# One stage of a four-layer convolution kernel: the first k and v projections on four row tiles instead of the whole array

## The chip, the cores and the metric

The kernel runs on all eight cores of one Trainium2 chip. Each core takes one image of the batch of eight; the cores exchange nothing. The metric is device time in microseconds (us), that of the slowest core. TensorE is called PE in rows, its weight loads PEld, VectorE DVE, ScalarE ACT, GpSimd POOL, and SP is the engine whose queue issues nearly all transfers.

## The reference

The input is x of shape (8, 32, 128, 128). Four layers stand one behind the other, each added to its own input after a normalization of every channel over the image:

```
x = x + L0(gn(x))
x = x + L1(gn(x))
x = x + L2(gn(x))
x = x + L3(gn(x))
```

Only L0, an attention in the frequency domain, is touched:

```
q  = depthwise3x3(conv1x1(x, q_w))
kv = depthwise7x7(conv1x1(x, kv_w))            # 32 -> 64 channels
k, v = kv[:, :32], kv[:, 32:]
out = ifft2(fft2(q in 8x8 patches) * fft2(k in 8x8 patches))
out = layernorm over channels(out) * ln_w + ln_b
out = conv1x1(out * v, proj_w) + proj_b
```

## The kernel before, in words

On a core the 128 rows of the image lie as four bands (BLK = 4) of 32 channels on the 128 partitions: partition 32g + c holds channel c of band g. All data are 32-bit floats.

Layer 0 is done as matmuls with tables. A 7x7 depthwise convolution and the transform of an 8x8 patch are linear in the 16x16 pixels around the patch, so each channel has a table that does both. `make_tq` (L600) and `make_tk` (L615) build the tables for q and k with 16 and 32 matmuls in PSUM banks 5, 6, 7, 4 in turn; VectorE copies them to SBUF (L1403, L1408), and for q ScalarE copies a part once more (L1103). The table for v comes from memory.

The data side are "windows": for each 8x8 block of pixels the value of k and v on the pixels as partitions. A matmul with a piece of the normalized image as stationary operand (128 partitions = 4 bands x 32 channels, 128 columns = pixels) and the 1x1 weights as moving operand does the 1x1 convolution and this transposition in one. The weights are block-diagonal over the four bands, 128 columns of one half (`cc`) of the channels of k and v; three quarters of the block are zeros. The image is worked in two halves of rows, `half`, and the channels in two halves, `cc`; a pair is a part, and `window_jobs` lists the jobs of each part. A job of kind KV is four such matmuls (L640) for one piece `i` into one bank, which ScalarE copies out with one instruction of 128x512 (L1034). A job SIDE is three matmuls (L644) and three small copies (L1038). A job Q (part with cc = 0 only) is four matmuls with 100 columns (L651) and one copy (L1041). Half 0 has for each cc six KV jobs and one SIDE job, and eight Q jobs.

`patch_conv` (32 matmuls with tables of k and v, L682, then 8 or 16 with the table of q, L693 and L698) multiplies windows by tables. There are eight in half 0: `STEP_ORDER` gives four for cc = 0, then four for cc = 1; of each four the last two use "odd" windows, copies of the even ones shifted by DMA (`odd_windows`, L515 and L518). ScalarE copies the results out (L1056, L1060), VectorE multiplies them (`product`, L1325), and from the third on the q matmuls of a patch convolution wait for the product of two before (`spec_ready`), since both use the same bank.

Every engine has its own fixed order, written by hand, and semaphores between them. PE: tables for q, all jobs of part (0, 0), tables for k, then the patch convolutions, with window jobs of later parts in the gaps behind them. `BETWEEN` sets these gaps: jobs of part (0, 1) in the first three, jobs of half 1 in the other five. The window jobs take banks 0 to 3 in turn, so a job can be filled while the one before is emptied.

```
kv = [(KV, i, mg) for mg in range(2) for i in NEW_PIECES[half]]
BETWEEN = spread(FIRST_JOB[0, 1], END_JOB[0, 1], STEPS - 1) + ...
windows(0, END_JOB[0, 0])
make_tk()
```

VectorE, behind its copies of the tables for k, does the scale factors of the batch norms (`batch_norms`, L1236 to L1248, small instructions, some of them in turn with GpSimd) and only then the first product. GpSimd cuts the strips that the Q jobs read (`cut_q`, L1677, L1681, signal `qs_edge`). SP's queue issues the odd windows of part (0, 0), three reloads of x (`x_rows`, L523), the odd windows of part (0, 1), five more reloads, and later transfers.

Of the kernel before, what the change touches and what calls it, by code (L numbers as in the profile page):

```python
# [11 lines left out]
P = 128  # L12

BLK = P // C
# [59 lines left out]
FIRST_JOB = {part: min(n for n, (p, _) in enumerate(JOBS) if p == part) for part in PARTS}  # L74
END_JOB = {part: 1 + max(n for n, (p, _) in enumerate(JOBS) if p == part) for part in PARTS}
# [25 lines left out]
ODD_Q = END_JOB[1, 0] - NQP // NWP  # L101
BETWEEN = spread(FIRST_JOB[0, 1], END_JOB[0, 1], STEPS - 1) + spread(FIRST_JOB[1, 0], ODD_Q, STEPS) + [(ODD_Q, END_JOB[1, 0])]
NB = BANK // C
# [25 lines left out]
def columns(parts):  # L129
    at, out = 0, {}  # L130
    for name, n in parts:
# [8 lines left out]

DATA, N_DATA = columns([("wkv", 2 * P), ("wq", P), ("proj", BLK * C), ("alpha", EXPERTS), ("ln_w", C), ("ln_b", C)]
                       + [(v, 1) for v in VECS])
# [10 lines left out]
GNB = 4  # L153
TABLE_BANKS = (5, 6, 7, 4)
K_BANKS = TABLE_BANKS + (5, 4, 6, 7)

# [10 lines left out]
def build(nc, bands_in, rows_in, data_in, const_in, late_data_in, late_const_in, ktoep_in, qtoep_in, vtab_in, experts_in, out):  # L167
    ctx = ExitStack()
    with ctx:
# [3 lines left out]
        def sem(name):  # L173
            return ctx.enter_context(nc.semaphore(name))
# [51 lines left out]
        cw["l3a"], cw["l3b"] = conv_w(l3w[:, 0:CW]), conv_w(l3w[:, CW:2 * CW])  # L226
        wkv, wq = d("wkv").rearrange("p (s n) -> p s n", s=2), d("wq")
        w3, proj = d("w3"), d("proj").rearrange("p (g o) -> p g o", g=BLK)
# [59 lines left out]
        def by_pixel(bank):  # L288
# [34 lines left out]
            sem(n) for n in ("xn_pad", "xn_act", "xn_dve", "xn_upper", "xn_lower", "xn_pool", "qs_pool", "qs_edge"))  # L323
        win_full, win_ev = sem("win_full"), sem("win_ev")
        odd_land = {part: sem("odd_land%d%d" % part) for part in PARTS}
        kv_full, q_full, k_ev, spec_ready, v_ev = (sem(n) for n in ("kv_full", "q_full", "k_ev", "spec_ready", "v_ev"))
# [91 lines left out]
        def slot(i, cc):  # L418

            return SLOTS // 2 * cc + min(i, N_PIECES - 1 - i)  # L420

        def slot_pair(half, cc, h):

            a, b = sorted((slot(2 * half + h, cc), slot(2 * half + h + 1, cc)))
            return slice(a, b + 1)
# [64 lines left out]
        def _(sp):  # L490
# [33 lines left out]

            odd_windows((0, 0))

# [46 lines left out]
        def _(pe):  # L573
# [29 lines left out]

            def make_tk():

                pe.wait_ge(ktoep_land, 16)
                for n in range(TK):
                    h, i = n // (TK // 2), n % (TK // 2)
                    if h == 0:
                        pe.wait_ge(tq_ev, i + 1)  # L610
                        pe.wait_ge(tq_swap, i + 1)
# [16 lines left out]
            def window_job(n):  # L628
# [3 lines left out]
                bank = ps[:, JOB_BANK[n], :]  # L632
                if jobs_in_bank(JOB_BANK[n], n):
                    pe.wait_ge(win_ev, jobs_in_bank(JOB_BANK[n], n))
# [20 lines left out]
            def windows(first, end):  # L655
                for n in range(first, end):
                    window_job(n)

            def patch_conv(n):

# [8 lines left out]
                if odd:  # L669
                    pe.wait_ge(odd_land[part], 32 * len(NEW_PIECES[half]))  # L670
                    if half == 1:
                        pe.wait_ge(odd_land[0, cc], 32 * len(NEW_PIECES[0]))
                else:
                    pe.wait_ge(win_ev, FIRST_JOB[part] + N_KV[part])
# [343 lines left out]
        def _(act):  # L1018
# [26 lines left out]
            def windows(first, end):  # L1045
                for n in range(first, end):
                    window_job(n)

            def patch_conv(n):
                half, cc, step = STEP_ORDER[n]  # L1050
# [181 lines left out]
        def _(dve):  # L1232
# [167 lines left out]
            for n, bank in enumerate(TABLE_BANKS):  # L1400
                c0 = BANK // NF * n
                dve.wait_ge(tq_full, n + 1)
                nc.vector.tensor_copy(tqv[0:MQ, c0:c0 + BANK // NF, 0:NF], ps[0:MQ, bank, :].rearrange("p (c m) -> p c m", m=NF)).then_inc(tq_ev, 1)  # L1403
            for n in range(TK):
                h, i = n // (TK // 2), n % (TK // 2)
# [631 lines left out]
```

## Time and profile before

| what | value |
|---|---|
| time, median of 3 runs | 310.59 us (310.23 to 310.63) |
| the profiled execution | 310.72 us |
| its span, slowest core | 308.9 us (the eight: 307.4 to 308.9) |
| PE busy | 297.3 us, 96% |
| DVE, ACT, POOL busy | 204.7, 146.7, 129.5 us |
| granted clock of PE | 0.998 to 1.000 on every core |

The span runs from the first to the last instruction of a core; the execution's time holds some 1.8 us around it. The page gives busy time by engine and, in 40 slices of the span, a digit for the busy share; the chain of waits follows the last instruction back to what released it, and so tells which engine sets the end at each moment. The trace keeps two records for every matmul of 32-bit data (12 matmuls of the program are x24 in the rows), and counts here are of records where a row is read, of matmuls where the program is.

### The profile page before, as it was taken

How to read it: one execution, taken by the hardware profiler on the slowest of the kernel's cores; microseconds unless marked ns; L12 is line 12 of the kernel's file. 1: busy time of each engine (PE TensorE's matmuls, PEld its weight loads, DVE VectorE, ACT ScalarE, POOL GpSimd, SP SyncE). 2: the span in 40 equal slices, each digit the busy share in tenths (PEclk: the TensorE clock that was granted, in tenths of full speed). 3: DMA queues.
4: the chain of work that ended last, by engine and by line, in shares of the span. 5: the costliest groups of instructions: out<-in, count | busy, mean ns of one | idle time of the engine just before them, and what ended most of it. 6: DMA issues, size and time to landing. Idle time of an engine off the chain costs nothing.

```text
span 308.9 us, 10045 instructions; the slowest of 8 cores (307.4 to 308.9 us)
## 1 busy us (share of the span) xinstructions
PE 297.3 (96%) x4366; PEld 202.3 (65%) x4366; DVE 204.7 (66%) x385; ACT 146.7 (47%) x275; POOL 129.5 (42%) x171
## 2 busy tenths in 40 slices
PE   8989999999999998899999999999999999899995
PEld 3589999999599893767873423335433334478694
DVE  2650568244696679785107809966999799897565
ACT  1076159788568582476342045200875300474841
POOL 2091077574943467273001052000900485692463
PEclk9999999999999999999999999999999999999999
DMA  6999603933343009304420004700036200037633
GB/s 177 287 332 317 163 2 107 230 111 103 77 117 82 4 2 284 79 4 96 98 67 2 0 0 97 177 11 0 3 78 142 65 0 2 2 80 183 161 137 138
DMA packets 11212, 31.04 MB, mean 100 GB/s; under 512 B 1856, under 2 KB 3392, under 8 KB 10592
## 3 DMA queue, kind: packets, MB, share of 16 engines
q1 hardware_dynamic: 11120, 30.27, 36.7%
q8 instruction: 34, 0.56, 0.8%
q0 software_dynamic: 48, 0.13, 0.1%
q14 instruction: 10, 0.08, 0.1%
HBM read 12.92 MB, written 2.10 MB: 49 GB/s over the span
## 4 chain that ended last, share of the span: by engine, by line
PE 69%; DVE 13%; issue 6%; DMA 4%; ACT 2%; SPq 2%; POOL 2%; POOLq 0%; ACTq 0%; DVEq 0%
PE ps L767 21%; PE ps L682 10%; PE ps L782 7%; PE ps L640 6%; PE ps L651 5%; PE ps L806 4%; DMA arena<-q_toeplitz 3%; DVE xs L1553 3%; PE ps L615 2%; PE ps L698 2%; PE ps L706 2%; DVE xs L1562 1%; PE ps L900 1%; PE ps L693 1%; PE ps L792 1%
## 5 line engine op out<-in xcount | busy, mean ns | idle before, releaser
L767 PE MATMUL ps<-arena 128*32 128x512 f32 (+3 forms) x840 | 84.4, 556 | 0.4 <-DMA arena<-arena 0.3
L767 PEld LDWEIGHTS ps<-arena 128*32 128x32 f32 x840 | 32.0, 108 | 50.2 <-issue 47.2
L682 PE MATMUL ps<-arena,tv 128*64 128x64 f32 x512 | 33.0, 223 | 0.0
L682 PE MATMUL ps<-arena,tk 128*64 128x64 f32 x512 | 33.0, 223 | 0.0
L682 PEld LDWEIGHTS ps<-arena,tk 128*64 128x64 f32 x512 | 31.2, 138 | 1.5 <-issue 0.4
L682 PEld LDWEIGHTS ps<-arena,tv 128*64 128x64 f32 x512 | 31.3, 138 | 1.1 <-issue 1.1
L1056 ACT ACTIVATE arena<-ps 64x512 f32<-64x512 f32 (+1 forms) x40 | 23.5, 588 | 17.4 <-PE ps L682 16.9
L1325 DVE TENSOR_TENSOR arena<-ps,arena 64x256 f32<-64x256 f32 x32 | 13.5, 422 | 15.7 <-ACT arena L1056 15.4
L1794 POOL TENSOR_TENSOR xs<-xs,arena 128x256 f32<-128x256 f32 x16 | 13.9, 897 | 22.6 <-DVE xs L1553 22.6
L577 PE MATMUL ps<-tk 128*128 128x512 f32 (+1 forms) x42 | 21.6, 652 | 1.5 <-DVE tk L1381 1.5
L1027 ACT ACTIVATE arena<-xs,small 128x512 f32<-128x512 f32 (+2 forms) x18 | 12.1, 756 | 22.1 <-DVE small L1291 22.1
L1652 POOL TENSOR_TENSOR small<-small,const 128x1 f32<-128x1 f32 x4 | 2.2, 562 | 48.0 <-DVE small L1287 48.0
L806 PE MATMUL ps<-arena,tq 128*32 128x256 f32 (+1 forms) x256 | 22.0, 380 | 0.0
L806 PE MATMUL ps<-arena,l3w 128*32 128x256 f32 (+1 forms) x256 | 22.0, 380 | 0.0
L782 PE MATMUL ps<-arena 128*32 128x192 f32 (+4 forms) x432 | 20.6, 352 | 0.4 <-DVE arena L1301 0.4
L640 PE MATMUL ps<-data,arena 128*128 128x128 f32 x160 | 20.4, 279 | 0.4 <-ACT arena L1038 0.4
L1706 POOL TENSOR_TENSOR arena<-arena,data 128x256 f32<-128x256 f32 x16 | 11.6, 724 | 21.5 <-ACT arena L1060 21.5
L640 PEld LDWEIGHTS ps<-data,arena 128*128 128x128 f32 x160 | 18.7, 192 | 1.7 <-issue 0.8
L782 PEld LDWEIGHTS ps<-arena 128*32 128x32 f32 x432 | 16.3, 111 | 5.1 <-issue 1.2
L1195 ACT ACTIVATE arena<-xs,small 128x512 f32<-128x512 f32 (+2 forms) x9 | 6.5, 759 | 23.4 <-DVE small L1291 23.4
L1829 POOL TENSOR_TENSOR arena<-arena 128x512 f32<-128x512 f32 x8 | 9.8, 1236 | 14.0 <-ACT arena L1228 14.0
L1670 POOL TENSOR_SCALAR arena<-xs,small 64x512 f32<-64x512 f32 (+2 forms) x18 | 15.1, 852 | 0.7 <-DVE small L1291 0.6
(174 smaller groups left out, 606.5 us busy)
## 6 DMA issues: line engine op xcount, KB each, us to landing
arena<-arena SPq DMA_DIRECT2D x32, 132.0 KB, 2.4
arena<-arena SPq DMA_DIRECT2D x16, 196.0 KB, 3.0
arena<-arena SPq DMA_DIRECT2D x10, 288.0 KB, 5.0
arena<-arena SPq DMA_DIRECT2D x10, 287.0 KB, 5.1
arena<-k_toeplitz SPq DMA_DIRECT2D x1, 2048.0 KB, 16.4
tv<-v_table SPq DMA_DIRECT2D x2, 1024.0 KB, 21.2
xs<-x_rows SPq DMA_DIRECT2D x8, 256.0 KB, 3.7
arena<-arena SPq DMA_DIRECT2D x16, 119.0 KB, 2.3
```

Source lines behind the costliest of these rows:

```text
L577: nc.tensor.matmul(ps[:, bank, 0:cols], rows[:, 0:P], rows[:, 0:cols], start=True, stop=True)
L640: last = nc.tensor.matmul(bank.rearrange("p (c j g) -> p c j g", j=WJ, g=BLK)[:, :, m, :], xn_flat[:, i, at:at + P], wkv[:, cc], start=Tru ...
L651: last = nc.tensor.matmul(bank[0:MQ].rearrange("p (c j g) -> p c j g", j=WJ, g=BLK)[:, :, m, :], qs[:, j, y0:y0 + WINQ, :].rearrange("p y ...
L682: last = nc.tensor.matmul(ps[NF * v:NF * (v + 1), b, c:BANK:NCH], t[:, h, ch0 + c, :], kvt[:, slot_pair(half, cc, h), odd, v, ch0 - CC * c ...
L767: last = nc.tensor.matmul(ps[C * r:C * (r + 1), n if bank is None else bank, W * q.start:W * q.stop], w[:, r, dx, :], buf[:, q0 + q.start: ...
L782: last = nc.tensor.matmul(o, w[:, r, dx, :], eighths(buf[:, q0 + q.start:q0 + q.stop, x0:x0 + W])[:, :, :, s0:s1], start=(dx == 0), stop=( ...
L806: last = nc.tensor.matmul(ps[C * r:C * (r + 1), bank, W * q.start + par:W * q.stop:2], table, buf[:, q0 + q.start:q0 + q.stop, x0:x0 + W - ...
L1027: nc.scalar.activation(nin[0][:, q0:q1, LEFT:LEFT + W], xq[:, q0:q1, :], ACT.Identity, bias=nmr, scale=rstd).then_inc(nin_a, 1)
L1056: last = nc.scalar.activation(spec[to:to + p1 - p0, :, sub, ch0:ch0 + NCH], bank[p0:p1], ACT.Copy)
L1325: last = nc.vector.tensor_tensor(part, bank[NF * s:NF * (s + 1)], part, ALU.mult)
L1670: nc.gpsimd.tensor_scalar(nin[1][0:64, q0:q1, LEFT:LEFT + W], xq[0:64, q0:q1, :], rstd[0:64, :], nmr[0:64, :], ALU.mult, ALU.add).then_inc ...
L1794: last = nc.gpsimd.tensor_tensor(x, x, e[:, :, 2 * par:2 * par + W // 2], ALU.add)
```

## The change

In half 0 the window jobs of kind KV and SIDE are dropped, for both cc. In their place stand seven "first jobs" (`FIRST_KV`), each for both channel halves at once: three with the first half of the pixels of a piece, one for the sides, three with the second half. A first job takes the bands apart: for each block of pixels four matmuls, one for each band `g`, with a stationary operand of 32 partitions x 128 columns and a moving operand of 64 columns (new weights `wkv_rows`, the plain 32 x 64 matrix, once per band), each into its own bank 0 to 3. A full job is 16 matmuls, the side job 12.

A first job uses all four of those banks, so it waits until the one before is emptied. ScalarE empties jobs 0, 4, 5 and 6, two instructions of 128x512 each; VectorE empties 1 and 2 likewise and 3 (sides) with three of 128x256. The instructions read across the four banks, innermost over the bands. The Q jobs of half 0 move to banks 5, 6, 7, 4, where the tables are made, and stand in pairs between the first jobs; the last two first jobs stand between pieces of `make_tk`. Parts (0, 1) have no jobs left, so the first three gaps behind patch convolutions are empty. The odd windows of half 0 are copied for both cc by one pair of DMAs per piece, twice as large, and SP's queue now issues all eight reloads of x in a row.

```diff
     kv.insert(len(NEW_PIECES[half]), (SIDE, NEW_PIECES[half], None))
+    if half == 0:
+        kv = []
...
-JOB_BANK = [n % WINDOW_BANKS if p != PARTS[-1] else LAST_BANKS[n - FIRST_JOB[PARTS[-1]]] for n, (p, _) in enumerate(JOBS)]
+TABLE_BANKS = (5, 6, 7, 4)
+JOB_BANK = [TABLE_BANKS[n % 4] if p[0] == 0 else n % WINDOW_BANKS if p != PARTS[-1] else LAST_BANKS[n - FIRST_JOB[PARTS[-1]]]
+            for n, (p, _) in enumerate(JOBS)]
...
+FIRST_KV = [(i, mg) for i in NEW_PIECES[0] for mg in range(1)] + [None] + [(i, 1) for i in NEW_PIECES[0]]
+FIRST_KV_DVE = 1, 2, 3
...
+        def first_banks(cc):
+
+            return ps[:, 0:BLK, 0:WJ * 2 * C].rearrange("p g (m s k) -> p s k m g", m=WJ, s=2)[:, cc]
...
+            def first_odd_windows():
+
+                sp.wait_ge(first_ev_dve, len(FIRST_KV_DVE))
+                for at, i in enumerate(NEW_PIECES[0]):
+                    a = slot(i, 0)
+                    even, odd = (kvt_flat[:, a:a + SLOTS // 2 + 1:SLOTS // 2, e] for e in range(2))
+                    sp.wait_ge(first_ev_act, first_kv_ev(FIRST_KV.index((i, 1)))[1])
+                    sp.dma_start(odd[0:NF], even[NF:P]).then_inc(odd_land[0, 0], 16)
+                    sp.dma_start(odd[NF:P, :, 0:C * NE - BLK], even[0:NF, :, BLK:]).then_inc(odd_land[0, 0], 16)
...
-            odd_windows((0, 0))
+            first_odd_windows()
...
-            odd_windows((0, 1))
...
+                if half == 0 and n < len(TABLE_BANKS):
+                    pe.wait_ge(tq_ev, n + 1)
+                    pe.wait_ge(tq_swap, n + 1)
+                elif jobs_in_bank(JOB_BANK[n], n):
...
+            def first_job(j):
+
+                if j:
+                    on_dve, on_act = first_kv_ev(j - 1)
+                    if j - 1 in FIRST_KV_DVE:
+                        pe.wait_ge(first_ev_dve, on_dve)
+                    else:
+                        pe.wait_ge(first_ev_act, on_act)
...
+                for at, (i, m) in enumerate(blocks):
+                    for g in range(BLK):
+                        last = nc.tensor.matmul(ps[:, g, 2 * C * at:2 * C * (at + 1)], xn_flat[C * g:C * (g + 1), i, P * m:P * (m + 1)],
+                                                wkv_rows[C * g:C * (g + 1), :], start=True, stop=True)
+                last.then_inc(first_full, 1)
...
-            windows(0, END_JOB[0, 0])
-            make_tk()
+            for j in range(5):
+                first_job(j)
+                if j < 4:
+                    windows(2 * j, 2 * j + 2)
+            for j in range(2):
+                make_tk(2 * j, 2 * j + 2)
+                first_job(5 + j)
+            make_tk(4, TK)
...
+                for cc in range(2):
+                    last = nc.scalar.activation(first_windows(i, cc, mg), first_banks(cc), ACT.Copy)
+                last.then_inc(first_ev_act, 1)
...
+            first_job(0)
             windows(0, END_JOB[0, 0])
+            for j in range(4, len(FIRST_KV)):
+                first_job(j)
...
+            for j in FIRST_KV_DVE:
+                dve.wait_ge(first_full, j + 1)
```

PE, from the last tables for q (L600, L638) to the first patch convolution (L682, L746). Before, with the KV jobs at L640, the sides at L644, the Q jobs at L651 and the tables for k at L615:

```order
L600 MATMUL ps<-arena 100x128 x16
L640 MATMUL ps<-data,arena 128x32x4 x12
L644 MATMUL ps<-data,arena 128x128 x3
L640 MATMUL ps<-data,arena 128x32x4 x12
L651 MATMUL ps<-data,arena 100x32x4 x32
L615 MATMUL ps<-arena 128x128 x32
```

Now, with the first jobs at L716, the Q jobs at L691 and the tables for k at L652 (from the second first job on):

```order
L716 MATMUL ps<-data,arena 128x64 x16
L691 MATMUL ps<-data,arena 100x32x4 x8
L716 MATMUL ps<-data,arena 128x64 x16
L691 MATMUL ps<-data,arena 100x32x4 x8
L716 MATMUL ps<-data,arena 128x64 x12
L691 MATMUL ps<-data,arena 100x32x4 x8
L716 MATMUL ps<-data,arena 128x64 x16
L652 MATMUL ps<-arena 128x128 x8
L716 MATMUL ps<-data,arena 128x64 x16
L652 MATMUL ps<-arena 128x128 x8
L716 MATMUL ps<-data,arena 128x64 x16
L652 MATMUL ps<-arena 128x128 x16
```

Ahead of these stand the first first job and the first two Q jobs. 108 matmuls with 32 rows have taken the place of 27 whole ones here and of 27 in the gaps, and there are seven blocks of them where there was one.

PE, the third gap behind a patch convolution. Before, with what the instructions wait for:

```order
L693 MATMUL ps<-arena,tq 64x64 [waits win_ev,spec_ready]
L693 MATMUL ps<-arena,tq 64x64 x7
L640 MATMUL ps<-data,arena 128x32x4 [waits win_ev]
L640 MATMUL ps<-data,arena 128x32x4 x3
L640 MATMUL ps<-data,arena 128x32x4 [waits win_ev]
L640 MATMUL ps<-data,arena 128x32x4 x3
L640 MATMUL ps<-data,arena 128x32x4 [waits win_ev]
L640 MATMUL ps<-data,arena 128x32x4 x3
L682 MATMUL ps<-arena,tk 64x64 [waits odd_land00,v_ev,k_ev]
```

Now:

```order
L757 MATMUL ps<-arena,tq 64x64 [waits win_ev,spec_ready]
L757 MATMUL ps<-arena,tq 64x64 x7
L746 MATMUL ps<-arena,tk 64x64 [waits odd_land00,v_ev,k_ev]
L746 MATMUL ps<-arena,tv 64x64
L746 MATMUL ps<-arena,tk 64x64
```

The three jobs are gone, and the wait of the q matmuls for `spec_ready` stays. In the same way two KV jobs left the first gap, and one KV and the SIDE job the second.

DVE, from the copies of the tables for q to the first product. Before:

```order
L1403 COPY tq<-ps 100x8x64 [waits tq_full] x4
L1408 COPY tk<-ps 128x512 [waits tk_full] x8
L1236 TENSOR_SCALAR small<-data 128x1 [waits data_land]
L1236 TENSOR_SCALAR small<-data 128x1 x3
L1240 TENSOR_TENSOR small<-data,small 128x1 [waits bn_pow]
L1240 TENSOR_TENSOR small<-data,small 128x1 x3
L1242 TENSOR_TENSOR small<-data 128x1 x2
L1244 TENSOR_SCALAR small<-data 128x1 x2
L1248 SCALAR_TENSOR_TENSOR small<-small,data 128x1 [waits bn_done]
L1248 SCALAR_TENSOR_TENSOR small<-small,data 128x1 x3
L1325 TENSOR_TENSOR arena<-ps,arena 64x2x32x4 [waits k_ev,q_full]
```

Now:

```order
L1484 COPY tq<-ps 100x8x64 [waits tq_full] x4
L1493 COPY arena<-ps 128x32x16 [waits first_full]
L1493 COPY arena<-ps 128x32x16
L1493 COPY arena<-ps 128x32x16 [waits first_full]
L1493 COPY arena<-ps 128x32x16
L1489 COPY arena<-ps 128x2x32x4 [waits first_full]
L1489 COPY arena<-ps 128x2x32x4 x2
L1499 COPY tk<-ps 128x512 [waits tk_full] x8
```

Seven copies have come in ahead of the tables for k; what follows them, down to the first product, is as before.

## Rows read from the trace of the kernel before

**Rows 1.** The page: span and instructions, busy time by engine (share of the span).
```profile
span 308.9 us, 10045 instructions; the slowest of 8 cores (307.4 to 308.9 us)
PE 297.3 (96%) x4366; PEld 202.3 (65%) x4366; DVE 204.7 (66%) x385; ACT 146.7 (47%) x275; POOL 129.5 (42%) x171
```

**Rows 2.** The chain of waits: start us, length us, engine and line; first jobs to patch convolutions.
```profile
18.92 2.68 PE ps L640 x24
21.60 0.67 PE ps L644 x6
22.27 2.68 PE ps L640 x24
24.95 6.99 PE ps L651 x64
31.94 7.30 PE ps L615 x64
39.24 2.02 PE ps L682 x64
41.25 0.47 PE ps L693 x16
41.72 1.98 PE ps L640 x16
...
46.18 1.09 PE ps L640 x8
47.27 0.67 PE ps L644 x6
...
49.96 0.50 PE ps L693 x16
50.46 2.88 PE ps L640 x24
53.34 2.02 PE ps L682 x64
```

**Rows 3.** The chain of waits, later: a patch convolution behind another, and a 3x3 convolution.
```profile
89.09 1.87 PE ps L682 x64
...
157.17 2.58 PE ps L767 x24
```

**Rows 4.** The timeline of PE (start, length, instruction, form out<-in, count, idle before).
```profile
118.79 1.08 PE L706 MATMUL ps<-arena,const 128*64 128x512 f32 x4 [0.96 <-DVE xs L1368]
119.80 3.70 PE L748 MATMUL ps<-xs,const 128*128 128x512 f32 x8
```

**Rows 5.** The timeline of POOL: the strips for the Q jobs.
```profile
15.45 4.78 POOL L1677 TENSOR_SCALAR arena<-xs,small 128x162 f32<-128x162 f32 x3 [0.30 <-DVE small L1291]
20.29 0.23 POOL L1681 MEMSET arena<- 32x160 f32 x1
```

**Rows 6.** The timeline of ACT: last copy of tables for q, first two window jobs.
```profile
19.88 0.39 ACT L1103 ACTIVATE tq<-ps 100x256 f32<-100x256 f32 x1 [0.21 <-DVE tq L1403]
20.16 1.18 ACT L1034 ACTIVATE arena<-ps 128x512 f32<-128x512 f32 x2
```

**Rows 7.** The timeline of DVE: tables for q and k, batch norms, first two products.
```profile
17.44 2.40 DVE L1403 COPY tq<-ps 100x512 f32<-100x512 f32 x4
...
39.28 0.69 DVE L1408 COPY tk<-ps 128x512 f32<-128x512 f32 x1 [0.20 <-PE ps L615]
39.88 0.33 DVE L1236 TENSOR_SCALAR small<-data 128x1 f32<-128x1 f32 x4
...
43.12 3.23 DVE L1242 TENSOR_TENSOR small<-data 128x1 f32<-128x1 f32 x2
...
48.00 3.48 DVE L1325 TENSOR_TENSOR arena<-ps,arena 64x256 f32<-64x256 f32 x8
```

**Rows 8.** Transfers issued from 22 to 36 us: count, KB each, median us to landing.
```profile
arena<-arena SPq DMA_DIRECT2D x3, 288.0 KB, 8.5
```

**Rows 9.** By stretch: length, busy PE PEld DVE ACT POOL, granted clock, DMA share, GB/s.
```profile
40.00:43.00 3.00, 3.00 (x72) 2.93 (x68) 0.70 (x7) 1.68 (x3) 2.64 (x6) 1.00 0.03 5
...
118.00:120.00 2.00, 1.21 (x5) 0.43 (x6) 1.97 (x5) 0.01 (x1) 1.26 (x1) 1.00 0.97 286
```

More of the change, by code:

```diff
@@ L69, in window_jobs @@
     kv.insert(len(NEW_PIECES[half]), (SIDE, NEW_PIECES[half], None))
+    if half == 0:
+        kv = []
     return kv + [(Q, row, wg) for wg in range(NQP // NWP) for row in range(2)] if cc == 0 else kv
 JOBS = [(part, job) for part in PARTS for job in window_jobs(*part)]
-FIRST_JOB = {part: min(n for n, (p, _) in enumerate(JOBS) if p == part) for part in PARTS}
-END_JOB = {part: 1 + max(n for n, (p, _) in enumerate(JOBS) if p == part) for part in PARTS}
+END_JOB = {part: sum(p <= part for p, _ in JOBS) for part in PARTS}
+FIRST_JOB = {part: END_JOB[part] - sum(p == part for p, _ in JOBS) for part in PARTS}
 N_KV = {part: sum(p == part and job[0] != Q for p, job in JOBS) for part in PARTS}
 LAST_BANKS = 4, 5, 6, 7, 6
-JOB_BANK = [n % WINDOW_BANKS if p != PARTS[-1] else LAST_BANKS[n - FIRST_JOB[PARTS[-1]]] for n, (p, _) in enumerate(JOBS)]
+TABLE_BANKS = (5, 6, 7, 4)
+JOB_BANK = [TABLE_BANKS[n % 4] if p[0] == 0 else n % WINDOW_BANKS if p != PARTS[-1] else LAST_BANKS[n - FIRST_JOB[PARTS[-1]]]
+            for n, (p, _) in enumerate(JOBS)]
 N_JOBS = len(JOBS)
@@ L101, with first_kv_ev @@
 ODD_Q = END_JOB[1, 0] - NQP // NWP
+FIRST_KV = [(i, mg) for i in NEW_PIECES[0] for mg in range(1)] + [None] + [(i, 1) for i in NEW_PIECES[0]]
+FIRST_KV_DVE = 1, 2, 3
+def first_kv_ev(j):
+    return sum(n in FIRST_KV_DVE for n in range(j + 1)), sum(n not in FIRST_KV_DVE for n in range(j + 1))
 BETWEEN = spread(FIRST_JOB[0, 1], END_JOB[0, 1], STEPS - 1) + spread(FIRST_JOB[1, 0], ODD_Q, STEPS) + [(ODD_Q, END_JOB[1, 0])]
@@ L139 @@
         "bn1_g", "bn1_b", "bn1_m", "bn1_v", "bn2_g", "bn2_b", "bn2_m", "bn2_v"]
-DATA, N_DATA = columns([("wkv", 2 * P), ("wq", P), ("proj", BLK * C), ("alpha", EXPERTS), ("ln_w", C), ("ln_b", C)]
+DATA, N_DATA = columns([("wkv", 2 * P), ("wkv_rows", 2 * C), ("wq", P), ("proj", BLK * C), ("alpha", EXPERTS), ("ln_w", C), ("ln_b", C)]
                        + [(v, 1) for v in VECS])
@@ L153 @@
 GNB = 4
-TABLE_BANKS = (5, 6, 7, 4)
 K_BANKS = TABLE_BANKS + (5, 4, 6, 7)
@@ L420, in slot, with first_windows, first_side_windows, first_side_banks @@
             return SLOTS // 2 * cc + min(i, N_PIECES - 1 - i)
+        def first_windows(i, cc, mg):
+            return kvt[:, slot(i, cc), 0, :, :, NWP * mg:NWP * (mg + 1)].rearrange("p v c (m g) -> p (v c) m g", g=BLK)
+        def first_banks(cc):
+            return ps[:, 0:BLK, 0:WJ * 2 * C].rearrange("p g (m s k) -> p s k m g", m=WJ, s=2)[:, cc]
+        def first_side_windows(i):
+            return kvt[:, slot(i, 0):slot(i, 1) + 1:SLOTS // 2, 0, :, :, NEO:].rearrange("p s v c g -> p s (v c) g")
+        def first_side_banks(at):
+            return ps[:, 0:BLK, 2 * C * at:2 * C * (at + 1)].rearrange("p g (s k) -> p s k g", s=2)
         def slot_pair(half, cc, h):
@@ L602, in make_tq, with make_tk @@
                     last.then_inc(tq_full, 1)
-            def make_tk():
+            def make_tk(first, end):
                 pe.wait_ge(ktoep_land, 16)
-                for n in range(TK):
+                for n in range(first, end):
                     h, i = n // (TK // 2), n % (TK // 2)
                     if h == 0:
-                        pe.wait_ge(tq_ev, i + 1)
-                        pe.wait_ge(tq_swap, i + 1)
+                        pe.wait_ge(win_ev, jobs_in_bank(K_BANKS[n], END_JOB[0, 0]))
                     else:
@@ L657, in windows @@
                     window_job(n)
+            def first_job(j):
[5 more added lines that the diff above has]
+                        pe.wait_ge(first_ev_act, on_act)
+                if FIRST_KV[j] is None:
+                    blocks = [(i, NM) for i in sorted(NEW_PIECES[0])]
+                else:
+                    i, mg = FIRST_KV[j]
+                    if mg == 0:
+                        xn_ready(i)
+                    blocks = [(i, WJ * mg + m) for m in range(WJ)]
+                for at, (i, m) in enumerate(blocks):
[3 more added lines that the diff above has]
+                last.then_inc(first_full, 1)
             def patch_conv(n):
@@ L669, in patch_conv @@
                 if odd:
-                    pe.wait_ge(odd_land[part], 32 * len(NEW_PIECES[half]))
+                    pe.wait_ge(odd_land[0, 0], 32 * len(NEW_PIECES[0]))
                     if half == 1:
-                        pe.wait_ge(odd_land[0, cc], 32 * len(NEW_PIECES[0]))
+                        pe.wait_ge(odd_land[part], 32 * len(NEW_PIECES[1]))
+                elif half == 0:
+                    pe.wait_ge(first_ev_dve, len(FIRST_KV_DVE))
+                    pe.wait_ge(first_ev_act, len(FIRST_KV) - len(FIRST_KV_DVE))
                 else:
@@ L1403, in _ @@
                 nc.vector.tensor_copy(tqv[0:MQ, c0:c0 + BANK // NF, 0:NF], ps[0:MQ, bank, :].rearrange("p (c m) -> p c m", m=NF)).then_inc(tq_ev, 1)
+            for j in FIRST_KV_DVE:
+                dve.wait_ge(first_full, j + 1)
+                if FIRST_KV[j] is None:
+                    for at, i in enumerate(sorted(NEW_PIECES[0])):
+                        last = nc.vector.tensor_copy(first_side_windows(i), first_side_banks(at))
+                else:
+                    i, mg = FIRST_KV[j]
+                    for cc in range(2):
+                        last = nc.vector.tensor_copy(first_windows(i, cc, mg), first_banks(cc))
+                last.then_inc(first_ev_dve, 1)
             for n in range(TK):
@@ L1987 @@
     put("wkv", wkv.reshape(P, 2, BLK, 2, CC).transpose(0, 3, 1, 4, 2))
+    put("wkv_rows", np.tile(kv.T.reshape(C, 2, 2, CC).transpose(0, 2, 1, 3).reshape(C, 2 * C), (BLK, 1)))
     put("wq", block_diagonal(a["L0_conv_q_w"][:, :, 0, 0].T).reshape(P, BLK, C).transpose(0, 2, 1))
```

7 lines of the change are left out of this document (5 added, 2 removed).

## The prediction

> **What bounds the kernel now.** I read the page first: TensorE is busy 96% of the span, the next engine 66% [rows 1]. So I went to the chain of waits between 17 and 60 us. There every piece is a TensorE piece, each beginning where the one before ends, from the first window job at 18.92 through the tables for k to the patch convolutions [rows 2]. In this stretch a microsecond of matmuls taken away is a microsecond gained, unless something else has then become the last to arrive. So the third view is the timelines of the other engines, to see how late they are where TensorE would come earlier. The sum below is made against the profiled execution, 310.72 us (span 308.9), which lies 0.13 above the median of 310.59.
>
> **What the change removes.** In front of the patch convolutions 2.68 + 0.67 + 2.68 = 6.03 us of KV and SIDE jobs, part (0, 0) [rows 2]. In the first three gaps 1.98 us, 1.09 + 0.67 us and 2.88 us, part (0, 1) [rows 2]. Each gap costs a little more: a patch convolution behind window jobs takes 2.02 us, one behind another 1.87 [rows 2, 3], so 0.15 for the way back into 64-column tiles.
>
> **What it adds on TensorE.** Six jobs of 32 records and one of 24, on four row tiles. A record of a whole-array matmul with 128 weight columns costs 2.68 / 24 = 0.112 us here [rows 2]. No row of this kernel shows a row tile. The nearest are column tiles: 24 records of the 3x3 convolution, 512 columns each on four column tiles, take 2.58 us, 0.43 for four [rows 3], while one record with 512 columns on the whole array takes 3.70 / 8 = 0.46 [rows 4]. Four column tiles thus work fully at once. I take the same for row tiles: four records, which load 128 weight columns each, in 0.112. A job is then 32 / 4 x 0.112 = 0.89, the sides 0.67, all seven 6 x 0.893 + 0.67 = 6.03 us. The bounds: all four at once (6.03), two at once (12.06), one behind the other (24.1).
>
> **Changing tiles.** 16 records of KV jobs behind a patch convolution take 1.98 instead of 16 x 0.1117 = 1.79, 8 take 1.09 instead of 0.89, 24 take 2.88 instead of 2.68 [rows 2]: going from 64-column tiles into 128 weight columns costs 0.20. The new order goes between whole array and row tiles 14 times, into and out of each of seven jobs. The price for row tiles is unseen; its bounds are 0 (weights loaded ahead, nothing drained) and 0.20, and I take 0.20, because the row tiles also load 128 columns. [...]
>
> **The front, step by step.** First job 0 starts at 18.92 and takes 0.20 + 0.89, to 20.01. The first Q jobs need the strips, which GpSimd finishes at 20.29 + 0.23 = 20.52 [rows 5]; before, they came at 24.95 and this was hidden. So TensorE waits to about 20.58, with 0.06 taken for the signal, and the wait swallows the change of tiles into job 0 and would swallow half a microsecond more. From there: Q jobs 6.99, tables for k 7.30 [rows 2], first jobs 1 to 6 at 6.03 - 0.89 = 5.14, and 13 changes x 0.20 = 2.6. The first patch convolution starts at 20.58 + 22.03 = 42.61 instead of 39.24: **3.37 us later**. The six microseconds removed in front have paid for the new jobs, and the changes of tiles and the wait are on top.
>
> **The emptying costs nothing, if it is as fast as before.** A first job waits for the emptying of the one before. In between stand two Q jobs, 2 x 0.87 + 0.20 = 1.95 us. Two copies of 128x512 take 1.18 us on ScalarE [rows 6] and about 1.29 on VectorE (0.69 for one, 0.60 more for the next) [rows 7]. ScalarE is free of the tables for q at 19.88 + 0.39 = 20.27 [rows 6], VectorE at 17.44 + 2.40 = 19.84 [rows 7], so neither is late for jobs 0 and 1. Jobs 4 and 5 have two tables for k behind them, 1.8 us, job 6 four.
>
> **Where the gaps' 6.6 us go.** The q matmuls of the third patch convolution wait for the first product. VectorE makes it behind its copies of the tables for k and the batch norms, among them 3.23 us for two tiny instructions; the first two products run from 48.00 to 51.48, so the first ends at 49.74 [rows 7]. Before, the q matmuls began at 49.96 and took 0.50 instead of 0.47 [rows 2]: they were already released by this product, with no slack. It ends 10.50 us behind the start of the first patch convolution, and VectorE's order from the last tables on is unchanged, so it moves with that start to 42.61 + 10.50 = 53.11. TensorE, with empty gaps, would be there at 42.61 + 2.02 + 0.47 + 1.87 + 0.47 + 1.87 = 49.3. It waits 3.8 us, and **the first two gaps gain nothing**. The third gains in full, 2.88 + 0.15 = 3.03 us: the second product ends 1.52 us behind the start of these q matmuls, the next q matmuls come 0.50 + 1.87 = 2.37 us behind. From there TensorE's order is the old one, with the same lags of the others.
>
> **What else moves, at nothing.** The odd windows of half 0 are six transfers twice as large. The last pair leaves when ScalarE has emptied job 6, at about 40; a pair half as large took 8.5 us to land in the full stretch of 22 to 36 us [rows 8], but from 40 us on the DMA engines stand at 0.03 [rows 9]. They are needed at 47.6, and harm only from 51.2 on, since that patch convolution waits for the product anyway. On SP's queue the reloads of x lose the six transfers that stood among them; their use is later. GpSimd's second cut of strips waits for fewer jobs, and still comes behind the batch norms. ScalarE loses nine copies in the gaps, none of which is in the chain [rows 2].
>
> **The sum.** +3.37 - 3.03 = +0.34: 310.72 + 0.34 = **311.1 us**. Against the median that is 0.15% slower, within the 0.2% (0.62 us) that a measurement of this kernel can just tell from no change.
>
> **The rivals.**
> 1. **Changes between row tiles and whole array are free, or cheap.** For it: weights of another row group may load beside running matmuls. Against it: both directions between column tiles cost, 0.20 and 0.15 [rows 2, 3]. Then 310.72 + 0.34 - 2.6 = 308.5; at half price 309.8, faster.
> 2. **Row tiles do not work all four at once** (slower). For it: no row shows them, and they feed from different partitions where column tiles share them. Two at once is 6.03 us more, less the 0.5 that the wait for the strips swallows: 316.6. One behind the other 18.1 more: 328.7. It decides from a round of 0.115 instead of 0.112. The Trainium skill, TensorE: Matmul & The Clock Gate, section Measured speedup vs the span model, gives 3.07 for four row tiles at 512 columns; by that the jobs would take 6.03 x 4 / 3.07 = 7.9 us and the kernel, as an estimate, 312.9.
> 3. **Reading across four banks is slow** (slower). The copies read four banks in turn, element by element; no row shows that. Up to about 0.9 us for a copy the Q jobs cover it. At twice the time, 2.5 us against 1.95, each of some five waits costs 0.65: 314.3. A copy quicker than before gains nothing, since nothing waits.
> 4. **The clock falls in the new idle stretch** (slower). The longest idle time of TensorE that I read behind 17 us is 0.96 [rows 4], and the granted clock is 1.00 even where TensorE works 1.21 of 2 us [rows 9]; the new stretch is 3.8 us of nothing. At 1.2 instead of 2.4 GHz the next q matmuls, patch convolution and gap, 0.50 + 1.87 + 0.47 + 1.98 = 4.8 us, would take up to 4.8 more; half of that gives 313.5.
>
> **How the numbers follow.** Forecast 0.40, and by itself 310.5 to 311.8. Rival 1 0.28, rival 2 0.15, rival 3 0.07, rival 4 0.10. Faster by over 0.2%: rival 1 but for its dearest part, 0.26, and 0.04 of the forecast's spread: 0.30. Within 0.2%: 0.24 of the forecast and 0.02 of rival 1: 0.26. Slower: 0.12 of the forecast, rivals 2 to 4: 0.44. Cases of both signs hold much of the chance, so the range reaches from rival 1 at its best, 308.3, to rival 3 at its dearest, 314.5, which takes in the milder half of rival 2 and most of rival 4; two row tiles at once or fewer, and the clock at its worst, are left out, about 0.13.
>
> **What would show it.** Right: a first job takes about 0.9 to 1.1 us in the chain and its four banks' matmuls start within some ns of each other; the first Q job waits for POOL's strips; the first patch convolution starts near 42.6; TensorE then idles for 3 to 4 us in the third patch convolution, ended by DVE's product, with the batch norms in the chain. Wrong: a first job of 1.8 us or more (rival 2); next matmuls of another tile shape with no added time (rival 1); first jobs that wait for ACT or DVE (rival 3); a granted clock under 1.00 from 53 us on (rival 4); or q matmuls that no longer wait for the product, with which the first two gaps would be gained too.

## The result, and the profile after

The changed kernel takes 319.13 us (median of 4 runs, 318.29 to 319.72), beside 310.58 for the kernel before on the same chip: ratio 1.0279, 95% interval 1.0264 to 1.0294, **slower by 8.55 us**. The forecast was 311.1, within 308.3 to 314.5.

The page, answering to [rows 1]: TensorE is no busier, it has stood still longer.

```profile
span 317.9 us, 10254 instructions; the slowest of 8 cores (312.9 to 317.9 us)
...
PE 297.8 (94%) x4474; PEld 200.4 (63%) x4474; DVE 206.1 (65%) x392; ACT 143.1 (45%) x265; POOL 127.6 (40%) x171
```

What TensorE waited for between 17 and 100 us on core 7, the slowest (engine, line, releaser: us, times, longest). In the trace of before only the last of these four stands in that stretch (there L640 for ACT L1038).

```profile
PE ps L746 <- DMA arena<-arena: 7.1, 1, 7.1
PE ps L691 <- POOL arena L1772: 1.8, 1, 1.8
PE ps L770 <- ACT arena L1111: 0.8, 1, 0.8
PE ps L680 <- ACT arena L1108: 0.4, 1, 0.4
```

The first is the third patch convolution, waiting for the odd windows. The chain of waits on core 0, where nothing was disturbed in front (start us, length us, piece):

```profile
36.70 0.61 SPq L543
37.31 0.04 issue
37.36 2.47 SPq L544
39.83 0.04 issue
39.87 2.30 SPq L543
42.18 0.04 issue
42.22 11.40 DMA arena<-arena
53.62 0.14 issue
53.76 3.60 PE ps L746 x64
57.36 0.47 PE ps L757 x16
57.83 1.87 PE ps L746 x64
```

SP's queue itself now needs 2.3 to 2.5 us for some issues, against 0.6 to 0.7 for the first ones; the DMA share is 1.02 to 1.03 there, from 38 to 42 us. The last transfer leaves at 42.22 and lands 11.40 later. The patch convolution behind it takes 3.60 us, the next one 1.87. What the two differ in is shown by the stretches of the same core (us, PE busy, granted clock, DMA share, GB/s):

```profile
42.00:47.00 5.00, 5.00 (x163) 1.00 1.04 222
47.00:50.00 3.00, 0.14 (x6) 1.00 1.05 219
50.00:51.00 1.00, 0.00 (x0) 0.65 0.98 192
51.00:52.00 1.00, 0.00 (x0) 0.50 0.90 191
52.00:54.00 2.00, 0.24 (x4) 0.50 0.77 185
54.00:56.00 2.00, 2.00 (x42) 0.50 0.06 18
```

TensorE does nothing from 47.1 us on; the granted clock falls to 0.50 (1.2 GHz) between 50 and 51 and is still there when the data have come. This is so on all eight cores. On two of them, 3 and 7, it also fell in front, behind the wait for GpSimd's strips (core 7):

```profile
20.00:24.00 4.00, 3.04 (x24) 0.74 0.96 313
24.00:28.00 4.00, 4.00 (x43) 0.50 0.96 322
```

The row tiles themselves are as forecast. The chain of core 0, with two Q jobs in each piece of L691, and two groups of copies behind first jobs, of ScalarE and of VectorE (timelines):

```profile
20.80 1.96 PE ps L691 x16
22.76 1.05 PE ps L716 x32
23.81 1.92 PE ps L691 x16
```

```profile
20.32 1.08 ACT L1124 ACTIVATE arena<-ps 128x512 f32<-128x512 f32 x2
```

```profile
23.87 1.29 DVE L1493 COPY arena<-ps 128x512 f32<-128x512 f32 x2 [3.87 <-PE ps L716]
```

### The profile page after: what moved, and what is told of

Its sections match the earlier page's. It is cut to its first block, busy times and chain, and to the rows that moved or that the text cites. A ratio compares the mean times of both kernels' runs of the same rounds, so it can differ in the third digit from the quotient of the medians.

```text
span 317.9 us, 10254 instructions; the slowest of 8 cores (312.9 to 317.9 us)
## 1 busy us (share of the span) xinstructions
PE 297.8 (94%) x4474; PEld 200.4 (63%) x4474; DVE 206.1 (65%) x392; ACT 143.1 (45%) x265; POOL 127.6 (40%) x171
## 4 chain that ended last, share of the span: by engine, by line
PE 75%; DMA 7%; DVE 5%; POOL 4%; ACT 3%; issue 3%; SPq 3%; POOLq 0%; ACTq 0%; DVEq 0%
PE ps L831 27%; PE ps L746 9%; PE ps L870 8%; PE ps L846 6%; PE ps L691 4%; DMA arena<-arena 4%; DMA xs<-x_bands 3%; PE ps L680 2%; PE ps L997 2%; PE ps L762 2%; PE ps L856 2%; PE ps L716 2%; PE ps L770 2%; POOL arena L1768 1%; PE ps L970 1%
## 5 line engine op out<-in xcount | busy, mean ns | idle before, releaser
L746 PE MATMUL ps<-arena,tk 128*64 128x64 f32 x512 | 34.9, 230 | 7.1 <-DMA arena<-arena 7.1
L746 PEld LDWEIGHTS ps<-arena,tk 128*64 128x64 f32 x512 | 33.3, 145 | 8.3 <-issue 7.5
L746 PE MATMUL ps<-arena,tv 128*64 128x64 f32 x512 | 34.9, 230 | 0.0
L746 PEld LDWEIGHTS ps<-arena,tv 128*64 128x64 f32 x512 | 33.3, 145 | 1.1 <-issue 1.1
L615 PE MATMUL ps<-tk 128*128 128x512 f32 (+1 forms) x42 | 21.3, 642 | 1.5 <-DVE tk L1462 1.5
L1885 POOL TENSOR_TENSOR xs<-xs,arena 128x256 f32<-128x256 f32 x16 | 12.2, 789 | 23.0 <-DVE xs L1644 23.0
L691 PE MATMUL ps<-data,arena 128*100 128x128 f32 x128 | 17.9, 302 | 1.8 <-POOL arena L1772 1.8
L691 PEld LDWEIGHTS ps<-data,arena 128*100 128x100 f32 x128 | 16.5, 187 | 2.3 <-DVE tq L1484 1.9
```

The costliest lines, as they stand in the source:

```text
L615: nc.tensor.matmul(ps[:, bank, 0:cols], rows[:, 0:P], rows[:, 0:cols], start=True, stop=True)
L691: last = nc.tensor.matmul(bank[0:MQ].rearrange("p (c j g) -> p c j g", j=WJ, g=BLK)[:, :, m, :], qs[:, j, y0:y0 + WINQ, :].rearrange("p y ...
L746: last = nc.tensor.matmul(ps[NF * v:NF * (v + 1), b, c:BANK:NCH], t[:, h, ch0 + c, :], kvt[:, slot_pair(half, cc, h), odd, v, ch0 - CC * c ...
L1885: last = nc.gpsimd.tensor_tensor(x, x, e[:, :, 2 * par:2 * par + W // 2], ALU.add)
```

## The experiments

Theory 1: the odd windows, twice the bytes in front of the third patch convolution, end the wait. Theory 2: the fall of the clock adds to it. The rival is the prediction's own: VectorE's product would end the wait at nearly the same time.

**1. Which arrives last?** `e1` sends the first channel half's odd windows first and waits for these alone; `e3` makes the product early instead (`batch_norms_rest` is `batch_norms` from its wait for `bn_pow` on).

```diff
-                for at, i in enumerate(NEW_PIECES[0]):
+                for cc in range(2):
+                    for i in NEW_PIECES[0]:
+                        even, odd = (kvt_flat[:, slot(i, cc), e] for e in range(2))
...
-                    sp.dma_start(odd[0:NF], even[NF:P]).then_inc(odd_land[0, 0], 16)
+                        sp.dma_start(odd[0:NF], even[NF:P]).then_inc(odd_land[0, cc], 16)
...
-                    pe.wait_ge(odd_land[0, 0], 32 * len(NEW_PIECES[0]))
+                    pe.wait_ge(odd_land[0, cc], 32 * len(NEW_PIECES[0]))
```

```diff
             for n in range(2 * STEPS):
                 product(n)
+                if n == 5:
+                    batch_norms_rest()
```

> The changed kernel at 319.1 us, with the odd windows of the first channel half sent first, in transfers of half the size, and only those waited for by the third patch convolution. Theory 1 (the size of the transfers ends the wait): the k and v matmuls of the third patch convolution start at about 48 us instead of 53 to 57, its q matmuls then wait for VectorE's product at about 53 to 54; 314 to 317 us. Theory 2 (the product would have ended the wait at nearly the same time anyway, and the rest is the clock): 318 to 320 us, and the granted clock falls in the idle stretch as before. Under both the clock may still fall between the two sets of matmuls.

> The changed kernel with the second part of VectorE's batch norms moved behind the sixth product, so that the first products come about 4 us earlier. Theory 1 (the transfers end the wait): no gain, 318.5 to 319.5 us, the third patch convolution still starts when the odd windows land. The prediction's theory (the product ends the wait): about 3.8 us less, 315 us.

Measured: `e1` 312.05 us, ratio 1.0044 (1.0015 to 1.0072), 7 us back, more than expected; `e3` 318.99, ratio 1.0268 (1.0213 to 1.0323), nothing. The transfers ended the wait. In `e1` the wait is now the forecast's (core 0):

```profile
PE ps L691 <- POOL arena L1772: 1.8, 1, 1.8
PE ps L757 <- DVE arena L1406: 1.4, 1, 1.4
```

TensorE waits 1.4 us for the product there, and stands 0.7 us more with nothing in the profile to wait for, where it waited 6.6 us on this core in the changed kernel. In that stretch the clock stays at 1.00 on seven of eight cores. In front it still fell on one, core 4, behind a wait of 1.8 us for the strips (0.63 from 20 to 24 us), and that core is the slowest.

**2. What does the clock cost?** Matmuls that nobody reads (`keep_warm`: bank, number, columns) fill the idle stretches. `e2` overfilled them: a filling matmul of 512 columns is two records and took 0.875 us (24 records in 10.50), twice what I had reckoned. `e5` and `e6` are the repair: two of 256 columns in front; in `e6` six of 512 more at the third patch convolution. `e7` is `e1` with the two in front.

```diff
+                if n == 2:
...
+                    keep_warm(0, 6)
                 if odd:
...
                 first_job(j)
+                if j == 0:
...
+                    keep_warm(TABLE_BANKS[0], 2, cols=256)
```

> The changed kernel with matmuls that nobody reads in its two idle stretches: six of 256 columns behind the first row-tile job, twelve of 512 columns in front of the third patch convolution. All waits stay. If the clock costs what the trace suggests (1.6 to 1.8 us at the third patch convolution, 0.6 in the pieces behind it, 1.7 to 2.6 in front on two of eight cores), the granted clock stays at 1.00 and the time is 314 to 317 us. If the fall of the clock is only a sign of the waits and costs nothing, 319 us.

> The changed kernel with two filling matmuls of 256 columns (0.93 us together) behind the first row-tile job, so that TensorE idles about 1 us in front of the first Q jobs instead of about 2. If that idle time is what makes the granted clock fall in front on some cores, it stays at 1.00 there on all eight, the slowest core comes down to what the others had, 313 to 314.5 us of span, and the time to 315 to 316.5 us. If it falls anyway, 319 us.

> The same with six filling matmuls of 512 columns more (5.25 us) in front of the third patch convolution, which fit into the wait for the odd windows this time. If the clock costs there what its rows say (1.5 us in the patch convolution, 0.3 to 0.8 behind it), the granted clock stays at 1.00 and the time is 312.5 to 314.5 us. If the fall there costs nothing that counts, as the kernel before: 315 to 316.5 us.

> The odd windows of the first channel half first, and the two filling matmuls in front; batch norms where they were. The product ends the wait at the third patch convolution: the sum of the prediction applies with the clock at 1.00 nearly throughout, 309 to 310.8 us. If the fall in front costs nothing, 312 us as without the filling.

Measured: `e2` 319.67, ratio 1.0281 (1.0244 to 1.0319): the clock is kept, but its filling at the third patch convolution runs to 59.38 us, past the landing of the data. `e5` 317.12, ratio 1.0215 (1.0196 to 1.0233): 2.0 us back, less than expected (315 to 316.5); the clock stays at 1.00 in front on all eight cores. `e6` 314.45, ratio 1.0139 (1.0122 to 1.0155): 2.7 us more, at the upper end of the expectation; the wait for the transfers remains, 2.7 us of it unfilled on the slowest core. Its stretches on core 0 end at full clock, where the changed kernel showed 0.50:

```profile
52.00:54.00 2.00, 0.97 (x32) 1.00 0.23 78
54.00:56.00 2.00, 2.00 (x77) 1.00 0.04 12
```

`e7` 311.82, ratio 1.0044 (1.0031 to 1.0056), a microsecond above its expectation: the clock fell to 0.68 to 0.75 between 50 and 54 us on four cores, on three of them behind 1.4 to 1.7 us of waiting for the product, on core 4 behind a stall of 1.9 us for which the profile names nothing.

So the 8.55 us part, by differences of medians, as 2.0 for the clock in front, 2.7 for the clock at the third patch convolution, 2.6 for the transfers' wait (`e6` to `e7`), and 1.2 that is left in `e7`; by the ratios they are 2.0, 2.4, 2.9 and 1.4. These are the steps of this order of mending: the third is net of the clock that falls in `e7`, so the split between clock and wait is not exact.

**3. Everything mended in half 0, and still no gain.** `e4` joins the split transfers and late batch norms with six filling matmuls of 256 columns, too many by 1.9 us; `e8` has two.

> The three together, without filling matmuls at the third patch convolution: first channel half's odd windows first, batch norms' second part late, six filling matmuls in front. Theory 1 and the clock together: neither transfers nor product are late by more than about 1 us, TensorE never idles more than 1 us behind 21 us, the clock stays at 1.00; the first three gaps are gained, 3.4 us lost in front and 6.6 to 7.1 gained: 306.5 to 308.5 us, below the kernel before. If the row tiles themselves cost more than their records show, 310 us or more.

> The same with the second part of the batch norms behind the sixth product as well: neither transfers, product nor clock end a wait of more than 1 us. The version with six filling matmuls in front took 311.3 us, of which 1.9 us were filling beyond the wait: 309.0 to 309.8 us, below the kernel before by 0.3 to 0.5%. If the product was no cost any more with the transfers split, the same as without this move.

Measured: `e4` 311.27, ratio 1.0019 (0.9994 to 1.0044), `e8` 310.41, ratio 1.0002 (0.9990 to 1.0014): the kernel before, once more. Both expectations were too hopeful. In `e8` two stalls of 0.7 and 0.9 us stand in the third and fourth patch convolution, and the inverse transforms (L770, L706 in the kernel before, from products back to pixels) wait for ScalarE:

```profile
PE ps L757 <- issue: 0.9, 1, 0.9
PE ps L770 <- ACT arena L1115: 0.8, 1, 0.8
```

**4. The banks.** That last wait is in every trace with the change's order of banks. Window jobs take banks by their number; the change has 14 numbered jobs fewer ahead of half 1, so all of half 1 moves by two banks, and the first inverse transform gets the bank of the last job in front of it. `e11` does only this to the kernel before (the diff); `e9` undoes it in `e8`, as all later versions do.

```diff
-JOB_BANK = [n % WINDOW_BANKS if p != PARTS[-1] else LAST_BANKS[n - FIRST_JOB[PARTS[-1]]] for n, (p, _) in enumerate(JOBS)]
+JOB_BANK = [(n + 2 * p[0]) % WINDOW_BANKS if p != PARTS[-1] else LAST_BANKS[n - FIRST_JOB[PARTS[-1]]] for n, (p, _) in enumerate(JOBS)]
```

> The kernel before with nothing but the banks of the window jobs of half 1 moved by two, as the change moves them. Theory: the inverse transforms wait for ScalarE by up to 0.8 us; 311.0 to 311.4 us, 0.2 to 0.3% slower than before. Rival: the stage behind has the slack, 310.4 to 310.7 us.

> The version with odd windows split, two filling matmuls and late batch norms, and with the window jobs of half 1 back in the banks that they had before (the new numbering of jobs had moved them by two). Theory: since the renumbering, the inverse transforms behind the eighth patch convolution wait 0.8 us for ScalarE, in every trace of the new order and in none of before; with the old banks this wait goes and the time is 309.4 to 309.9 us. Rival: ScalarE and VectorE take it back in the stage behind, 310.2 to 310.5 us.

Measured: `e11` 311.15, ratio 1.0033 (1.0016 to 1.0051), with the same wait new in its trace:

```profile
PE ps L706 <- ACT arena L1041: 0.8, 1, 0.8
```

`e9` 310.45, ratio 0.9999 (0.9979 to 1.0019): the wait is gone from its trace, the time is not. The renumbering costs about 1 us by itself; here something behind took it back.

**5. What takes it back?** `e10` is `e9` with the second channel half's odd windows sent only behind the third patch convolution's k and v. `e13` does without that wait and changes two orders instead: three reloads of x between the two sets of odd windows (first diff), and GpSimd's second strips ahead of its part of the batch norms (second diff). `e16` has the first alone; `e14` is `e13` without the late batch norms, `e15` is `e13` without the filling.

```diff
             for n in range(STEPS - 1):
                 x_rows(n)
+            first_odd_windows(1)
```

```diff
+            pool.wait_ge(win_full, END_JOB[0, 0])
+            cut_q(1)
             pool.wait_ge(bn_step, 1)
...
-            pool.wait_ge(win_full, END_JOB[0, 0])
-            cut_q(1)
```

> The same, and the odd windows of the second channel half are sent only when the third patch convolution's k and v are done. Theory: the two stalls of 0.7 and 0.9 us in the third and fourth patch convolution, in which TensorE waits for nothing that the profile shows, come from the full DMA engines; they go, and the time falls by up to 1.6 us against the version before it, to about 308 to 308.8. Rival: they stay, or the transfers then come late for the seventh patch convolution (needed at about 62 us, sent at about 50, 1.73 MB in some 8 us): same or slower.

> The version with the second channel half's odd windows late, and two changes of order: GpSimd cuts the second set of strips (which the reloads of x wait for) ahead of its part of the batch norms, and the first three reloads of x go out between the two sets of odd windows, as in the kernel before. Theory: the version before it was 2.8 us ahead at the inverse transforms (74.83 against 77.68) and lost all of it to GpSimd, which had waited 8.5 us for the reloads; now it keeps 1.5 to 3 us: 307.3 to 308.8 us. Rival: ScalarE and VectorE take it back behind 80 us whatever GpSimd does: 310 to 310.5 us.

> As the version with strips early, but GpSimd's order as it was: only the three reloads of x stand between the two sets of odd windows. They can leave from about 49.3 us, behind the strips; GpSimd's first bias then starts at about 53 instead of 60 and the stage behind is 1 to 2 us earlier, 308.5 to 309.8 us; but the second channel half's odd windows land at 62 to 63 us and may end a wait of up to 1 us at the seventh patch convolution.

> The same with the batch norms where they always stood. Theory: the four tiny instructions took 3.2 to 3.4 us because GpSimd cut strips at that time; with the strips cut early they take under 0.5 us, the product is not late, and the time is that of the version before it within 0.5 us. Rival: they are slow whatever GpSimd does, the product comes 2.5 to 3.5 us later and the time is 1 to 2 us more.

> As the version with strips early, without the two filling matmuls in front. If the clock falls in front on some cores as in the changed kernel, 1.5 to 2.5 us more in most runs, and a wider spread of runs; if it stays at 1.00, no difference.

Measured: `e10` 310.29, ratio 1.0001 (0.9993 to 1.0010). The two stalls are gone from their places, though four cores have one of 0.6 to 1.1 us in the seventh patch convolution instead. The inverse transforms start at 74.83 us on core 7, in the kernel before at 77.68 (core 6), and the end is where it was. Its chain has moved to GpSimd, which stood still until the first reload of x came (core 3):

```profile
54.29 6.00 DMA xs<-x_rows
60.29 0.09 issue
60.38 1.57 POOL xs L1827
...
80.47 1.27 POOL arena L1816
```

SP may send these reloads only when GpSimd has cut the second strips, 49.2 us here, and had the odd windows ahead of them. From there GpSimd's work on v and on the reloaded x follows without a gap up to the gating (the product of v with the normalized result) at 80.47. In the kernel before the gating starts at 80.64: the earlier stages had become free to end early, this one had not. `e13` 308.12, ratio 0.9913 (0.9894 to 0.9933), bears it out: the gating starts 3 us earlier, and the gain appears. GpSimd's timeline, the kernel before and then `e13`:

```profile
80.64 2.50 POOL L1714 TENSOR_TENSOR arena<-arena 128x512 f32<-128x512 f32 x2
```

```profile
77.66 2.50 POOL L1814 TENSOR_TENSOR arena<-arena 128x512 f32<-128x512 f32 x2
```

`e16`, with the reloads early but the strips late, is worse: 313.19, ratio 1.0064 (1.0037 to 1.0091). Its second odd windows end a wait of 3.2 us where I had allowed one, and the clock falls there to 0.50 as well.

```profile
PE ps L746 <- DMA arena<-arena: 3.2, 1, 3.2
```

**The best version is `e14`**, with the batch norms where they always were: 307.47 us, ratio 0.9895 (0.9875 to 0.9916), below both kernels. Its chain at the place of the former wait:

```profile
43.23 2.02 PE ps L746 x64
45.24 0.47 PE ps L757 x16
45.71 1.87 PE ps L746 x64
47.58 0.47 PE ps L757 x16
48.04 2.01 PE ps L746 x64
50.06 0.47 PE ps L757 x16
```

And the slow batch norms, first in the changed kernel, then in `e14` (VectorE's timeline):

```profile
48.98 3.35 DVE L1321 TENSOR_TENSOR small<-data,small 128x1 f32<-128x1 f32 x4 [2.29 <-POOL small L1826]
```

```profile
46.49 0.37 DVE L1325 TENSOR_TENSOR small<-data,small 128x1 f32<-128x1 f32 x4 [2.29 <-POOL small L1832]
```

The same four instructions take 3.35 us while GpSimd cuts strips (48.94 to 52.77) and 0.37 when it has cut them earlier. The Trainium skill, SBUF — State Buffer, section Who interferes with whom, says that a VectorE instruction with two SBUF inputs contends with a GpSimd instruction that reads SBUF. The trace agrees: the four have two such inputs, and GpSimd cuts the strips out of SBUF.

`e15`, without the filling: 309.26, ratio 0.9960 (0.9936 to 0.9985), with runs from 307.96 to 311.30. That is 1.1 us more than `e13`, where 1.5 to 2.5 had been expected. Core 5 waits 1.8 us for the strips and then shows this, core 0 of the same run stays at 1.00:

```profile
22.00:24.00 2.00, 2.00 (x17) 0.63 0.83 283
24.00:26.00 2.00, 2.00 (x33) 0.50 1.02 356
```

**6. Was the product a cost before?** `e12` is the kernel before with late batch norms.

> The kernel before with only the second part of the batch norms behind the sixth product. TensorE's chain there has no wait for VectorE, though no slack either: the same time, 310.3 to 310.8 us. If the product already cost the kernel before something, up to 0.5 us less.

Measured: 310.42, ratio 1.0002 (0.9993 to 1.0011). The early product is worth nothing where TensorE's chain has no wait for it, as the prediction read it.

## Why the prediction was wrong, step by step

- **Removed and added work: right.** A first job is 1.05 us in the chain, 0.83 for the sides. From the first Q job to the first patch convolution I summed 22.03 us; `e14` took 43.23 - 21.70 = 21.53. Rival 2 is out.
- **Changes of tiles: right in size.** A job with a change is 1.05, a pair of Q jobs 1.92, together 2.97 where the sum had 3.03 (1.09 and 1.94). A pair of Q jobs without a change was 6.99 / 4 = 1.75, so a change costs 0.17 where I took 0.20. Rival 1 is out.
- **The emptying: right.** 1.08 and 1.29 us for two copies across four banks. Rival 3 is out; by its own figures, 2.5 against 1.95, its price was 0.55 a wait and not 0.65.
- **The wait for the strips: right in kind, and mis-sized.** I gave it some half a microsecond; it was 1.6 on core 0 and 1.8 on core 7, because the first job ended earlier (at 19.21 on core 0, where I had 20.01). The larger miss is that I put only the wait in the sum: the clock fell behind it on two cores, and the slowest core is the time. That is 2.0 us (`e5`).
- **"What else moves, at nothing": wrong, and the step that failed.** I had the last pair leaving at about 40, which it began to do (39.87 and 42.22 on core 0), and let it land within 8.5 us or little more, from a pair half as large, because the engines had stood at 0.03 from 40 us on. But the kernel before had sent its odd windows from 23.8 us on; now that stretch is filled by the six transfers themselves. They are 3.53 MB (three of 576 KB and three of 574), and at the 222 GB/s of the row above that is, as an estimate, 15.9 us of full engines, whatever a single pair needs. On core 0 the DMA share is 0.50 from 34 to 36 us and 0.94 and more behind that, so the sum ends at about 51; from 49.84 on the first reloads of x leave and share the engines. The odd windows were needed at 47.1 there. They landed at 53.62, on the best core at 53.17 and on the slowest at 57.46, where I had put the harm at 51.2, and the patch convolution behind them, itself at the lower clock, came on top. The term that was missing is bytes by rate. The Trainium skill, DMA: Bandwidth & Descriptors, section Where 436 GB/s comes from, puts the bound of SBUF-to-SBUF transfers at 435 GB/s; the rows stay far below it, 192 to 222 with the share at 0.98 or more, so the sum goes by the measured rate.
- **Rival 4 was no rival but a consequence.** The clock fell in the idle stretch on every core, for some 2.7 us (`e5` to `e6`). I had priced it at up to 4.8 us for a stretch of 3.8, and given it 0.10 as if it excluded the forecast.
- **Where the gaps' time goes: the mechanism was there, hidden.** With transfers split (`e1`, `e7`) the product does end the wait. It released the q matmuls 52.13 - 42.94 = 9.2 us behind the start of the first patch convolution in `e7` (core 1), where I had 10.50.
- **Not in the prediction at all: the banks.** The renumbering costs 1.0 us by the ratio of `e11` (0.8 in its profile), a line of the diff that I read only as half 0's.
- **The sum.** The forecast was +0.34 us; with the banks' +1.0 that is +1.3, and `e7`, which mends transfers and front, stands at +1.4 by its ratio. That they agree is partly luck, since e7's clock falls and its product is earlier than forecast.

## What to carry to other kernels

When a change moves transfers, add up all bytes that are under way together and divide by the rate that a full stretch with the same kind of transfer shows (222 GB/s here; in front, where other data are loaded, full engines move 365, core 0 from 24 to 28 us). The latency of one transfer out of another stretch is no bound, and engines that are idle before the change need not be idle behind it. An idle stretch of TensorE is to be priced with the clock behind it, and on eight cores it only has to fall on one. A stage made shorter pays only as far as the next engine's queue allows: here the gain appeared only when GpSimd's strips, the reloads of x and the odd windows had been put in the order in which they are needed, and a renumbered table of banks was put back.

## What was not expected of the hardware

The clock fell behind 1.8 us without a matmul on some cores and not on others: on core 5 in `e15`, not on core 0 in `e1`, with the same wait of 1.8 us. Which ones it hits in front differs from run to run: cores 3 and 7 in the changed kernel, core 4 in `e1`, cores 1, 4 and 5 in `e15`.

In `e8` TensorE stalled for 0.7 and 0.9 us with nothing in the profile to wait for, in a stretch with the DMA share at 1.03. Full DMA engines alone do not explain it: in `e14` TensorE is busy 6.00 of 6 us at a share of 1.01 (54 to 60 us). The trace's DMA records point to TensorE's own instructions, which come by DMA too. The queue that the page of `e8` calls `q8 instruction` makes 35 transfers of 16 KB, one for every 256 of the 8956 instructions of PE and PEld. On all eight cores of `e8` and of `e9` the two stalls stand at the same two places of the program, 126 matmul records apart, with their weight loads 252 instructions, and each ends 1.3 to 1.7 us behind the end of such a transfer. In `e10` the transfer ahead of the seventh patch convolution begins at 59.8 to 60.8 us on four cores, which do not stall, and at 62.2 to 63.0 on the four that do. So late instructions fit these stalls. Two others of `e10`, of 0.7 and 0.8 us near 88 and 94 us, have no such transfer at that distance ahead of them. No run changed this alone, so it is a match in the records and not a cause shown by experiment.
